# Reordering GpSimd's work at the transition from attention to the experts

## The diff under test

GpSimd's instructions are the same before and after; their order at the start of the experts is another.

```diff
-            low_hidden(0, 0)
+            units(0, range(2), False)
+            rstd_chunk(1)
+            units(0, range(2, 3), False)
             for k in range(7, len(DOWN_STAGES)):
                 down_rest(k)
-            rstd_chunk(1)
-            units(0, range(1, AHEAD), False)
+            units(0, range(3, AHEAD), False)
```

## What the kernel has to compute

```python
# experts: 64 of width 64, 8 chosen for each token, and a shared one
def body(acc, ws):
    wg, wu, wdn, cw = ws
    hmid = jax.nn.silu(x @ wg) * (x @ wu)
    return (acc + cw[:, None] * (hmid @ wdn), None)
y, _ = jax.lax.scan(body, zeros_like(x), (We_gate, We_up, We_down, w_dense.T))
shared = jax.nn.silu(x @ Ws_gate) * (x @ Ws_up) @ Ws_down
return y + shared
```

## Where the time went without the edit

| | |
|---|---|
| median of three runs | 1005.09 us |
| profiled execution: its time, its span | 1008.18 us, 1006.5 us |
| TensorE matmul busy | 942.1 us (94%) |
| VectorE busy | 813.1 us (81%) |
| GpSimd busy | 634.5 us (63%) |
| ScalarE busy | 563.3 us (56%) |
| chain that ended last, share of TensorE | 71% |
| chain that ended last, share of VectorE | 13% |
| chain that ended last, share of GpSimd | 5% |

### Its profile

The page is one execution under the profiler, slowest core; times in us unless marked ns, Lnnn a source line. Parts: engine busy times, 40 slices in busy tenths (PEclk is TensorE's granted clock), DMA queues, the critical chain, the costliest instruction groups (busy, mean ns, idle before and its releaser), DMA issues.

```text
span 1006.5 us, 20954 instructions
## 1 busy us (share of the span) xinstructions
PE 942.1 (94%) x5627; PEld 739.4 (73%) x5627; DVE 813.1 (81%) x1802; ACT 563.3 (56%) x974; POOL 634.5 (63%) x757
## 2 busy tenths in 40 slices
PE   3787589999999999989999999999999999999998
PEld 2564467777777777668788787887887887887886
DVE  5886588888898898778988879879879879888664
ACT  0344256666666656666556665664665565565554
POOL 7220666767766777865766666756766657666665
PEclk9999699999999999999999999999999999999999
DMA  9100011111111111123343443443433434433432
GB/s 356 45 0 1 16 26 29 26 29 28 27 28 30 30 28 28 54 93 112 121 146 104 132 134 100 136 126 114 133 123 117 140 105 128 141 106 125 145 126 63
DMA packets 64993, 89.33 MB, mean 89 GB/s; under 512 B 13104, under 2 KB 31664, under 8 KB 64688
## 3 DMA queue, kind: packets, MB, share of 16 engines
q1 hardware_dynamic: 64944, 88.73, 28.2%
HBM read 77.15 MB, written 3.15 MB: 80 GB/s over the span
## 4 chain that ended last, share of the span: by engine, by line
PE 71%; DVE 13%; issue 6%; POOL 5%; ACT 3%; DVEq 1%; DMA 0%; POOLq 0%; ACTq 0%
PE PS L816 5%; PE PS L817 5%; PE PS L818 5%; PE PT L816 5%; PE PT L818 5%; PE PT L817 5%; PE PB L1220 4%; PE PB L1217 4%; PE PB L1218 4%; PE PS L995 3%; PE PT L1018 3%; DVE BUF L1749 3%; PE PB L1033 3%; PE PT L1020 2%; PE PA L816 2%
## 5 line engine op out<-in xcount | busy, mean ns | idle before, releaser
L1749 DVE TENSOR_TENSOR BUF<-PS,CWB 128x512 f32<-128x512 f32 x256 | 175.4, 685 | 78.0 <-ACT PS L749 76.5
L749 ACT ACTIVATE PS<-PS 128x512 f32<-128x512 f32 x256 | 149.0, 582 | 118.9 <-PE PS L818 117.7
L1757 DVE TENSOR_TENSOR BUF<-BUF,PT 128x512 f32<-128x512 f32 x192 | 132.0, 687 | 9.8
L1445 DVE TENSOR_REDUCE MX<-PS 128x2 f32<-128x512 f32 (+1 forms) x192 | 128.5, 686 | 9.9 <-PE PS L984 6.4
L540 POOL TENSOR_TENSOR WL<-BUF,WH 128x512 fp32r<-128x512 f32 x64 | 83.1, 1298 | 69.8 <-ACT WH L759 69.5
L540 POOL TENSOR_TENSOR HID<-VP,HID 128x512 fp32r<-128x512 f32 x64 | 82.8, 1293 | 45.4 <-ACT HID L759 45.1
L816 PE MATMUL PS<-YHI,GUH 128*128 (+1 forms) x264 | 104.2, 395 | 6.9 <-DVE BUF L1757 6.9
L540 POOL TENSOR_TENSOR PRY<-BUF,PRY 128x512 fp32r<-128x512 f32 x64 | 83.0, 1297 | 40.7 <-ACT PRY L759 40.7
L662 ACT ACTIVATE BUF<-PT 128x1536 f32<-128x1536 f32 x64 | 93.0, 1453 | 26.8 <-PE PT L1020 26.8
L540 POOL TENSOR_TENSOR PRX<-BUF,PRX 128x512 fp32r<-128x512 f32 x64 | 83.1, 1299 | 36.8 <-ACT PRX L759 36.4
L817 PE MATMUL PS<-YLO,GUH 128*128 (+1 forms) x264 | 103.7, 393 | 0.0
(11 more groups left out here) (340 smaller groups left out, 2520.7 us busy)
## 6 DMA issues: line engine op xcount, KB each, us to landing
CWB<-CWD SPq DMA_DIRECT2D x512, 128.0 KB, 2.8
YLO<-YHI SPq DMA_DIRECT2D x256, 32.0 KB, 1.8
GUW<-gu SPq DMA_DIRECT2D x1, 4224.0 KB, 15.9
WD<-wd SPq DMA_DIRECT2D x1, 2112.0 KB, 21.1
X<-x SPq DMA_DIRECT2D x4, 512.0 KB, 5.8
out<-X SPq DMA_DIRECT2D x8, 256.0 KB, 2.8
W<-small SPq DMA_DIRECT2D x1, 960.0 KB, 7.8
CWD<-VP SPq DMA_DIRECT2D x14, 64.0 KB, 2.1
```

What stands on the lines that cost most here:

```text
L749: s.activation(EG[u % 3], EG[u % 3], ACT.Silu).then_inc(e_silu, 1)
L1445: v.tensor_reduce(MX[:, col:col + 512 // k], PS[:, bank * 512:(bank + 1) * 512].rearrange("p (j k) -> p j k", k=k), AX.X, ALU.max).then_in ...
L1749: v.tensor_tensor(SIL[u % 2], EG[u % 3], CW[u % SLOTS], ALU.mult).then_inc(e_act, 1)
L1757: v.tensor_tensor(PRF[u % 4], SIL[u % 2], EU[u % 3], ALU.mult).then_inc(e_prod, 1)
```

## A guess before measuring

The prediction took TensorE to bound the kernel where the change acts; 2.4 us of idle time plus 1.5 of clock minus 0.1 gave 3.8 us less, 1001.3 us, with 999.6 to 1004.0 in 8 of 10 cases.

## Timing with the edit

About level: a run takes 0.27% less time than it did.

The changed kernel took 1004.67 us (median of 22 executions, 1002.48 to 1006.85); the kernel before took 1007.33 us over its 22 executions, more than the 1005.09 us of its first three. The ratio is 0.9973 with an interval of 0.9965 to 0.998, so 2.7 us less (2.0 to 3.5). In a second comparison, with five executions of the changed kernel, it was 0.9962 (0.9948 to 0.9976), which is 3.8 us less (2.4 to 5.2). The profiled execution of the changed kernel took 1004.69 us, its span is 1003.0 us.

What follows compares the result with a forecast made beforehand.

Steps and rivals of the forecast that it cites:

- The low part and the power fit into GpSimd's idle time: GpSimd before the down weights' last low parts: both, with the small add about 2.5 us, fit into 3.48 us idle.
- 2.4 us of idle time are won: TensorE at unit 1's third down matmul: it issues near 441.3 us instead of 443.73, about 2.4 us won.
- VectorE starts its normalisation about 2.9 us earlier: VectorE, before unit 7's gate matmuls: its 2.51 us still end in time, a few tenths to spare; 0.1 us taken off.
- The clock stays up, 1.5 us more: TensorE behind the stall: eight matmuls from 443.73 to 447.1 need 1.9 us instead of 3.4, 1.5 us more won.
- VectorE's slack keeps the lead: After the stall: VectorE keeps slack until 465 us, 12.82 busy of 17.80, so the 3.8 us lead should last.
- the 3.8 of the sum: Whole forecast gain: 2.4 us of idle time plus 1.5 of clock minus 0.1 for the normalisation, 3.8 us.
- The base of the sum: Time of the kernel before, 1005.09 us, from which the forecast took 3.8 us to reach 1001.3.
- The worst case: Unit 3's low part, behind the down weights, and the normalisation both late: TensorE stops and loses clock twice, about 1007 us.

## Review

### Why the prediction was right in its mechanism and wrong in its size

The main cause of the gain is the idle time of TensorE before the third down matmul of unit 1, 2.28 us in the kernel before and none in the changed one. That matmul takes the low part that GpSimd makes of the unit's features. GpSimd now makes it, and the power of the variance with which VectorE normalises the next chunk's tokens, while it would have stood idle 3.48 us for ScalarE's rounding of the down weights.

The predicted time of 1001.3 us was too low by 3.4 us, and 1004.67 us lies above the range of 999.6 to 1004.0. Two steps failed: the kernel before was taken to need 1005.09 us where it needed 1007.33 (2.2 us of the miss), and 1.5 us of clock were counted in full where the clock does not fall in every execution (part of the other 1.1 us, the gain of 2.7 us instead of 3.8). Point by point:

- *The low part and the power fit into GpSimd's idle time.* Right. The power ends at 438.94 us (predicted 439.2; in the kernel before it was 442.44), unit 1's low part at 437.67.
- *2.4 us of idle time are won.* Right. From unit 0's first down matmul to the one that had waited, TensorE took 5.08 us before (438.65 to 443.73) and 2.63 after (438.43 to 441.06), 2.45 less.
- *VectorE starts its normalisation about 2.9 us earlier, and the product behind it is there in time, with a few tenths of a us to spare.* Right, and there was 0.8 us to spare; but the prediction counted this as a cost of 0.1 us and gave the power no weight in the gain. With the low part alone ahead of the down weights the kernel took 1007.28 us, no gain: TensorE idled 2.13 us before unit 7's gate matmuls, for the product behind the late normalisation. With the power alone ahead it took 1005.04 us, 2.3 us less than before (1.3 to 3.3), with 1.01 us of idle time left: the low part, still behind the down weights, no longer has the power in front of it either.
- *The clock stays up, 1.5 us more.* This step failed as a term that counts in full. In two of three profiles of the kernel before, seven or more matmuls behind the stall ran 0.43 us apart, against 0.23 at the full clock (1.2 against 2.4 GHz); in the third the stall was the same 2.29 us and none did, and unit 3 was reached in 9.23 us instead of 10.43. Beyond the stall's 2.45 us, the changed kernel gained 1.7 us up to unit 3 on the two profiles with the slow clock (4.12 in all), and 0.5 us on the one without (2.92 in all). The size fits where the clock falls, and 1.2 us of it are missing where it does not; the prediction read it from one trace. The Trainium skill, "TensorE: Matmul & The Clock Gate", Part 1, says that the number of slow matmuls at the start of one kernel changes from run to run; the three profiles show the like behind a stall.
- *VectorE's slack keeps the lead.* Nearly right. Against the first profile of the kernel before, the lead was 4.12 us at unit 3, 3.85 at unit 8 and 3.74 at the last pair. So 0.4 us was lost on the way, and the lead at the end was 0.1 us less than the 3.8 of the sum. About 0.27 us went before unit 8, where TensorE, now early, reaches the transposes of the exponentials of the experts' gate (the choice of experts for the next chunk) before ScalarE has made them. Their first weight load stood 0.48 us for ScalarE, and 0.14 us in the kernel before. A new wait for VectorE did not appear. The lines of the changed kernel:

```profile
455.73 0.60 ACT L716 ACTIVATE ROT<-PA 128x512 f32<-128x512 f32 x1
456.38 0.42 PEld L1082 LDWEIGHTS PA<-CF,ROT 128*128 128x128 f32 x4 [0.48 <-ACT ROT L716]
```

- *The base of the sum.* 3.8 us was taken from 1005.09 us, the median of three executions; over 22 the kernel before took 1007.33. These 2.2 us are the larger part of the miss. Taken from 1007.33 us, the same 3.8 would have given 1003.5, 1.1 us under the measured time.
- *The worst case*, two stalls and about 1007 us, did not happen in the changed kernel. With the low part alone ahead something near it did, through the late power: stops of 0.20 and 2.13 us, and 1007.28 us.

From unit 0 to the last pair the change gains 3.7 us against the profiles with the slow clock (560.45 - 556.71) and 2.8 us against the one without (559.52 - 556.71). The whole time fell by 2.7 us (2.0 to 3.5) in the first comparison, which is nearest to executions in which the clock rarely falls, and by 3.8 us (2.4 to 5.2) in the second, with fewer executions; two of three profiles had it fall. The granted clock of the executions does not settle it. Twice its shortfall from full clock times the span is 29.0 us in the mean of 62 executions of the kernel before and 27.0 us in 27 of the changed one, 2 us less, where the eight or so matmuls 0.43 us apart take 3.4 us. But it is 27.5 us in ten executions with the low part alone ahead, whose profile had the slow matmuls, and 27.2 us in nine with the power alone ahead, whose profile had none. That total holds the slow stretches of every stage.

How often the clock falls stays open, and so does whether some tenths of a us come from elsewhere: ahead of this stage, where the change moves nothing, the eight profiles reach it between 436.80 and 438.93 us.

### What to carry to other kernels

When an engine waits for a late input, work that stands behind it and is ready can be moved into that idle time; find first everything that the bounding engine will need next, for with the low part alone moved the stall came back one unit later and the gain was nothing. Read a gain from a clock that rises from more than one profile, and count it as a chance rather than a term. Where the effect is a third of a per cent, take the base from as many executions as the comparison will use, and compare traces from a matmul at the start of the stage.

### What the runs showed of the hardware that was not expected

The length of the stall does not settle whether the clock falls. Behind 2.29 us it fell in one profile of the kernel before and not in another; behind 2.13 us (the low part alone ahead) it fell, behind 1.01 us (the power alone ahead) it did not.

A normalising operation of VectorE (TENSOR_SCALAR, 128 x 128, from SBUF to SBUF) took 0.34 us while GpSimd was idle. Beside a row of GpSimd operations without a gap it took 0.68 to 4.01 us in this stage of the eight profiles, and each time ended 0.08 or 0.09 us after one of GpSimd's operations did. Often that was the next end: two such operations took 1.28 and 1.31 us in the kernel before, amid GpSimd's row. The longest came with the power alone ahead. First VectorE's line with its shortest, median and longest in ns and the two start times, then its timeline, then GpSimd's:

```profile
L1508 DVE TENSOR_SCALAR ROT<-X,LN x2: 336/2172/4009, 443.5 to 447.4; 128x128 f32 x2
```
```profile
443.48 4.27 DVE L1508 TENSOR_SCALAR ROT<-X,LN 128x128 f32 x2
447.67 0.68 DVE L1749 TENSOR_TENSOR BUF<-PS,CWB 128x512 f32<-128x512 f32 x1
```
```profile
443.60 1.30 POOL L540 TENSOR_TENSOR HID<-VP,HID 128x512 fp32r<-128x512 f32 x1
444.86 1.29 POOL L540 TENSOR_TENSOR WL<-BUF,WH 128x512 fp32r<-128x512 f32 x1
446.10 1.30 POOL L540 TENSOR_TENSOR PRX<-BUF,PRX 128x512 fp32r<-128x512 f32 x1
449.99 1.30 POOL L540 TENSOR_TENSOR PRY<-BUF,PRY 128x512 fp32r<-128x512 f32 x1 [2.58 <-ACT PRY L759]
```

The first of the two took 4.01 us: it let three ends of GpSimd's operations pass and ended behind the last of the row, near 447.4 us. The second, then, took 0.34. Why it got through between two operations in some places and only behind the row here is not shown. The products' TENSOR_TENSOR operations, which read one input from PSUM, kept their 0.68 us beside the same GpSimd work. The Trainium skill, "Advanced Engine Details and Errata", Mode Summary of VectorE's performance modes, says that Vector operations in a two-port mode and GpSimd's instructions block each other. The rows agree for VectorE's side; GpSimd's own operations took 1.29 and 1.30 us beside it, as they did without it (1.30 at 449.99). It cost no idle time of TensorE here, as VectorE had the slack.
